# Edge attention: the source logits of heads 2 to 7 read from SBUF instead of PSUM, and broadcast to 128 partitions instead of 125

### What is the reference?

```python
s_u = x @ W_u.T + b_u                       # 625 x 8, by source node
s_v = x @ W_v.T                             # 625 x 8, by destination node
e = s_u[src] + s_v[dst]
e = jnp.where(e >= 0, e, 0.2 * e)
m = jax.ops.segment_max(e, dst, num_segments=n_nodes)
e_exp = jnp.exp(e - m[dst])
denom = jax.ops.segment_sum(e_exp, dst, num_segments=n_nodes)
probs = e_exp / denom[dst]
xh = x.reshape(n_nodes, head_dim, num_heads)
out = jax.ops.segment_sum(xh[src] * probs[:, None, :], dst, num_segments=n_nodes)
```

### What was edited?

`masked` reads the source logits of heads 2 to 7 from `u_wide` in SBUF. It waits there for the broadcast's semaphore instead of `u_full`. ScalarE's `spread` and its six calls go. `u_wide` is declared with 128 partitions, and both broadcasts write 128; the compute instructions still read the first 125 (`TP`).

```diff
-        u_wide = view(arena, 9 * N, TP, NX - 1, N)
+        u_wide = view(arena, 9 * N, 128, NX - 1, N)
...
                     h, t = divmod(i, NT)
-                    dve.wait_ge(u_full, h + 2 if h else 1)
                     if h >= 2:
+                        dve.wait_ge(u_in[h // 3 if h < 4 else 1], 16)
                         dve.wait_ge(bent_ready, i - 2 * NT + 1)
-                    return dve.tensor_tensor_reduce(raw[h % 2][:, t, :], PF[0:TP, 1024:1024 + N], maskb[:, t, :], 1.0, -1.0e28,
+                    else:
+                        dve.wait_ge(u_full, h + 2 if h else 1)
+                    u = u_wide[0:TP, h - 1, :] if h >= 2 else PF[0:TP, 1024:1024 + N]
+                    return dve.tensor_tensor_reduce(raw[h % 2][:, t, :], u, maskb[:, t, :], 1.0, -1.0e28,
                                                     ALU.subtract, ALU.max, umax[h % 2][:, t:t + 1])
...
-                def spread(h):
-
-                    act.wait_ge(shift_ready, h + 1)
-                    if h == 3:
-                        act.wait_ge(u_in[1], 16)
-                    act.activation(PF[0:TP, 1024:1024 + N], u_wide[:, h - 1, :], ACT.Copy).then_inc(u_full, 1)
-
...
-                    u = u_wide[:, h - 1, :] if h else PF[0:TP, 0:N]
+                    u = u_wide[0:TP, h - 1, :] if h else PF[0:TP, 0:N]
...
-                    if (i == 4 or i > NT and i % NT == 2) and i // NT + 2 < NX:
-                        spread(i // NT + 2)
...
-                                 u_rows[h0:h1, :].rearrange("(o h) n -> o (h n)", o=1).broadcast_to([TP, (h1 - h0) * N])
+                                 u_rows[h0:h1, :].rearrange("(o h) n -> o (h n)", o=1).broadcast_to([128, (h1 - h0) * N])
```

### What did one profiled run look like?

How to read it: one execution, slowest core, us unless ns; L and a number is a source line. 1 busy time by engine, 2 the same in 40 slices (tenths; PEclk the granted TensorE clock), 3 DMA queues, 4 the chain that set the end, 5 groups by cost and what they waited for, 6 DMA issues and landing times.

```text
span 918.0 us, 15530 instructions
## 1 busy us (share of the span) xinstructions
PE 855.9 (93%) x5665; PEld 685.1 (75%) x5665; DVE 434.0 (47%) x1401; ACT 281.6 (31%) x628; POOL 183.7 (20%) x193
## 2 busy tenths in 40 slices
PE   6999998899999899899987889999999999999897
PEld 4786656899999777689866778778787665666765
DVE  7889765522222330553367896522435143440623
ACT  4221562222222013333336993323211211115210
POOL 3001000222221200035436784000100300000230
PEclk9999999999999999999999899999999999999999
DMA  8403002388995603239642000343200100312696
GB/s 287 181 2 97 1 1 57 131 333 306 330 331 207 240 1 135 60 125 315 198 155 97 2 2 1 115 164 144 92 1 1 35 1 0 138 37 101 222 377 229
DMA packets 28150, 120.49 MB, mean 131 GB/s; under 512 B 5538, under 2 KB 10174, under 8 KB 20274
## 3 DMA queue, kind: packets, MB, share of 16 engines
q1 hardware_dynamic: 22514, 104.47, 32.1%
q0 software_dynamic: 5280, 14.95, 4.9%
q10 hardware_dynamic: 285, 0.13, 0.1%
HBM read 106.18 MB, written 13.36 MB: 130 GB/s over the span
## 4 chain that ended last, share of the span: by engine, by line
PE 74%; DVE 11%; DMA 6%; issue 4%; ACT 3%; POOL 1%; DVEq 0%; SPq 0%; POOLq 0%; ACTq 0%
PE PS L868 8%; PE PS L501 6%; PE PS L935 5%; PE PS L883 5%; PE PS L513 4%; PE PS L675 4%; PE PS L587 4%; PE PS L919 4%; PE PS L1339 3%; PE PS L467 3%; DMA arena<-flat_rows,route 2%; PE PS L959 2%; DMA arena<-u_rows 2%; PE PS L1010 2%; PE PS L999 2%
## 5 line engine op out<-in xcount | busy, mean ns | idle before, releaser
L467 PE MATMUL PS<-const 128*128 128x128 f32 x682 | 87.3, 279 | 8.0 <-DVE w L2109 2.8
L467 PEld LDWEIGHTS PS<-const 128*128 128x128 f32 x682 | 80.9, 192 | 14.1 <-issue 3.9
L868 PEld LDWEIGHTS PS<-HT,ring 128*128 128x128 f32 x680 | 78.5, 192 | 2.6 <-issue 1.8
L868 PE MATMUL PS<-HT,ring 128*128 128x128 f32 x680 | 79.1, 275 | 1.3 <-ACT HT L2407 0.8
L2834 POOL DMA_INDIRECT slot_rows<-ST,route x41 | 41.4, 1009 | 145.1 <-ACT ST L2555 93.9
L2779 POOL TENSOR_TENSOR col<-col,power 125x4 f32<-125x4 f32 (+4 forms) x14 | 12.5, 896 | 289.1 <-DVE col L1428 210.4
L2007 DVE TENSOR_TENSOR HT<-HT,PS 128x256 f32<-128x256 f32 (+1 forms) x51 | 19.1, 377 | 88.3 <-ACT HT L2544 70.8
L2873 POOL TENSOR_TENSOR arena<-arena,ring 125x625 f32<-125x625 f32 x40 | 55.7, 1425 | 22.0 <-ACT arena L2643 19.1
L883 PE MATMUL PS<-ring,HT 128*128 128x256 f32 x204 | 46.8, 379 | 0.0
L1819 DVE TENSOR_SCALAR HT<-MB 125x628 bf16<-125x628 f16 x106 | 40.1, 378 | 9.9 <-PE PS L675 6.0
L675 PE MATMUL PS<-HT 125*128 125x126 bf16 x530 | 39.1, 230 | 3.7 <-DVE HT L1820 3.7
(11 more groups left out here) (486 smaller groups left out, 1659.7 us busy)
## 6 DMA issues: line engine op xcount, KB each, us to landing
ring<-in_experts SPq DMA_DIRECT2D x17, 1386.0 KB, 6.5
ring<-in_experts SPq DMA_DIRECT2D x17, 768.0 KB, 6.1
ring<-in_experts SPq DMA_DIRECT2D x11, 1026.0 KB, 8.1
arena<-in_experts SPq DMA_DIRECT2D x10, 1024.0 KB, 10.5
ring<-in_experts SPq DMA_DIRECT2D x7, 1024.0 KB, 8.7
arena<-in_experts SPq DMA_DIRECT2D x6, 1026.0 KB, 7.6
arena<-in_gnn SPq DMA_DIRECT2D x5, 1024.0 KB, 5.8
ring<-in_experts SPq DMA_DIRECT2D x8, 513.0 KB, 3.8
```

Of the source, the lines that this page charges most:

```text
L467: pe.matmul(PS[:, bank, at:at + 128], ident, ident, start=True, stop=True)
L868: mm = pe.matmul(PS[:, bank, at:at + SLOTS], both[:, j, k, m * 128:(m + 1) * 128], xs[0][i % 2][:, k, :], start=(k == 0), stop=(k == KD - 1))
```

### How long did it take before?

| | |
|---|---|
| median of three runs | 921.02 us |
| profiled execution, its own time | 919.76 us |
| its span | 918.0 us |
| busy: PE, VectorE, ScalarE, GpSimd | 855.9, 434.0, 281.6, 183.7 us |
| chain that ended last: PE, VectorE, DMA, ScalarE, GpSimd | 74%, 11%, 6%, 3%, 1% |
| of it `DMA arena<-u_rows` | 2% |
| `arena<-u_rows`, the two broadcasts | 610.4 and 1525.9 KB |
| `ring<-in_experts`, 1386.0 KB each, 17 times | median 6.5 us from issue to landing |
| mean granted TensorE clock | 0.992 of full |

### Did it help?

The kernel now needs 1.8% more time.

The changed kernel takes 936.88 us, the median of four runs (935.76 to 939.22), against 920.84 us before: a ratio of 1.0182, 95% interval 1.0152 to 1.0212. It is slower by 16 us.

The account below looks back on a forecast made before the run. The prediction took VectorE's and GpSimd's mutually exclusive SBUF reads to pace the attention: thirty tiles at 61 to 66 us against a 55.9 us span, +5 to +10 us on 920.84, so 928 us, range 912 to 935.

Parts of the forecast that it names:

- the two engines' reads exclude each other: Edge attention: VectorE's maxima with two SBUF inputs and GpSimd's SBUF adds run in turn; if side by side, about 915 us.
- 30 such tiles take 61 to 66 us: Maxima of heads 2 to 7: add plus maximum in turn, 2.0 to 2.2 us a tile, thirty tiles 61 to 66 us.
- the subtraction: Edge attention: 61 to 66 us set against the old span of 55.9 us, removed waits already inside, giving +5 to +10 us.
- both engines were nearly fully loaded and none had slack: Edge attention, 484 to 566 us: GpSimd's adds 55.7, VectorE's maxima and counts 31.2 and 31.8; slack at most tenths per tile.
- the gain of the rest is 4 to 7 us: Edge attention: the broadcast wait gone, with its ScalarE copy and some 2 us of later waits for copies, gains 4 to 7 us.
- The share of the DMA: Logit broadcasts: ScalarE's 3.02 us wait for the second goes, as 128 partitions should take 10 us for 2.1 MB.

### Why was the prediction wrong: the direction and the cause held, the span that it subtracted was misread?

The prediction was 928 us, range 912 to 935; measured were 936.88, slower by 1.8%.

The main cause is contention for reads of SBUF. For 30 of the 40 masked maxima the change moved the second input from PSUM to SBUF, while GpSimd adds two SBUF tiles in the same stage. Such a maximum went from 0.80 to 1.37 us on average, and GpSimd's add from 1.43 to 1.70. With the source alone moved to SBUF the kernel took 933.54 us, a ratio of 1.0128 [1.0088, 1.0167]; with everything changed except the source it took 914.15 us, 0.9922 [0.9893, 0.9952]. With the source in SBUF and memsets in place of GpSimd's adds the maxima were back at 0.80 us, so it is the adds that hold them up. VectorE, which sets the pace of the attention, needed 17.2 us more for its maxima, and the attention took 12.9 us longer.

**That the two engines' reads exclude each other** was right. The trace before could not show it, since none of the maxima or counts of this stage had two SBUF inputs. The Trainium skill, "SBUF — State Buffer" (Who interferes with whom), states that a VectorE instruction with two SBUF inputs contends with a GpSimd instruction that reads SBUF, and not with one that only writes it; both halves agree with these traces (where the adds gave way to memsets within one trace, 1.17 to 1.89 us beside adds and 0.80 beside memsets).

**That 30 such tiles take 61 to 66 us**, an add and a maximum one after the other, was right in size, and partly by luck. They took 499.88 us, the start of the first, to 562.49, the end of the last, 62.6 us:

```profile
561.29 1.20 DVE L2093 CUSTOM_DVE_ANT_0 ring<-arena,MB 125x625 f32<-125x625 f32 x1
```

But the composition was another. Alternating with a maximum, an add takes 1.82 us from its start to the next, not 2.0, and thirty of these would be 55 us. What fills the time is VectorE's own program, a lengthened maximum and a count for every tile: between the first and the last maximum of heads 2 to 7 VectorE was busy 44.1 of 49.6 us before and 61.2 of 62.6 after. In the windows of the kernel after (length, then busy us of PE, PE's weight loads, VectorE, ScalarE, GpSimd, then the granted clock, the share of the DMA engines and GB/s) it is busy for 48.8 of the 50 us from 502.5 to 552.5:

```profile
502.50:518.50 16.00, 9.64 (x81) 8.24 (x83) 15.93 (x25) 7.59 (x10) 12.80 (x7) 0.84 0.01 2
518.50:534.50 16.00, 12.80 (x114) 10.68 (x112) 15.04 (x29) 12.17 (x17) 13.15 (x9) 0.84 0.00 1
534.50:552.50 18.00, 11.75 (x116) 9.83 (x115) 17.86 (x30) 12.34 (x17) 15.89 (x12) 0.86 0.00 1
```

**The step that failed** is the subtraction: "the maxima of heads 2 to 7 now span 491.14 to 547.04, 55.9 us". The maximum at 491.14 us is the first of head 1. VectorE works head by head, five maxima and then two small operations on their results, and VectorE's timeline of the kernel before shows that pair (lines 2098 and 2100) between head 1 and head 2:

```profile
495.50 0.80 DVE L2090 CUSTOM_DVE_ANT_0 ring<-PS,MB 125x625 f32<-125x625 f32 x1
496.22 0.08 DVE L2090 DVE_READ_ACCUMULATOR2_ANT col<- 125x1 f32 x1
496.34 0.17 DVE L2098 SCALAR_TENSOR_TENSOR PS<-col,PS 125x5 f32<-125x5 f32 x1
496.54 0.16 DVE L2100 SCALAR_TENSOR_TENSOR col<-col,PS 125x5 f32<-125x5 f32 x1
496.62 0.80 DVE L2109 TENSOR_TENSOR w<-PS,AT 125x625 f32<-125x625 f32 x1
497.46 0.81 DVE L2090 CUSTOM_DVE_ANT_0 ring<-PS,MB 125x625 f32<-125x625 f32 x1
```

Heads 2 to 7 span 497.46 to 547.04 us, 49.6 us. The same 61 to 66 us less 49.6 would have given +11 to +16 us, 932 to 937. The true difference of the two spans is 62.6 - 49.6 = 13.0 us, and the attention grew by 12.9. The rest of the attention did not change: from its start to the first of these maxima it is 17.08 us before and 16.95 after, from the last of them to its end 19.04 and 19.02.

**That both engines were nearly fully loaded and none had slack** held for a part of the stage only. The adds' 55.7 us and the maxima's and counts' 63.0 are 67% and 76% of the 83 us from 484 to 567. From 516 to 550 us VectorE was busy for 32.4 of 34 us, and there the longer maxima had nowhere to go.

**That the gain of the rest is 4 to 7 us** was right as a whole: with the source back in PSUM the changed kernel gained 7.1 us. The share of the DMA, a wait of 3.0 us on ScalarE, was put too high: the wider broadcasts alone gave a ratio of 0.998 [0.9958, 1.0001], from nothing to 4 us, although they landed in 7.8 us instead of up to 19.6. VectorE's waits for the copies fell by them from 3.5 to 1.8 us. In the changed kernel the gain is swallowed. VectorE's 3.5 us of waits for copies are gone, but its maxima take 40.7 + 7.7 - 31.2 = 17.2 us more; less these 3.5 and 0.7 us less waiting for PE, that is 13.0 us.

**What stays open:** the medians differ by 16.0 us (14.0 to 19.5 by the interval), the attention's two traces by 12.9. The kernel with the SBUF source alone came out 3.3 us below the changed kernel, while their attentions differ by 1.1 us (97.51 against 98.58). With the 13.0 us of the attention alone the kernel would have come out at 934 us, inside the stated range. The profiled executions differ by 19.3 us, of which 2.55 lie ahead of the attention and 3.87 behind it, where both kernels do the same work; but the traces of the kernel before, the wider broadcasts alone, the SBUF source alone and the changed kernel with the source put back also spread there, by 2.4 us ahead and 2.4 behind. No run isolates the remainder.

### What carries over to other kernels?

An input in PSUM can be what keeps VectorE and GpSimd from disturbing each other. Before a VectorE operand moves to SBUF, look at which GpSimd instructions run at the same time and whether they read SBUF; the copy into PSUM that looks wasteful cost 0.7 us a head on ScalarE here, its removal 0.57 us a tile on VectorE. When a new price of a span is set against the old span, name the first and the last instruction of both by head and tile, not by the first row that looks alike.

### What did the runs show of the hardware?

- The exclusion is by whole instructions and goes both ways: a maximum of 0.80 us that starts inside an add ends about 0.7 us behind it (1.17 to 1.89 us in all in head 2 of the changed kernel, 2.11 at most), and an add of 1.29 us between two maxima needs 1.82.
- The same maximum with one input in PSUM and one in SBUF took 0.80 us beside adds, in the kernel before and in the changed one with the source put back, and VectorE's counts, with inputs of the same kinds, stayed at 0.80 beside adds that were slowed to 1.70. It is the second SBUF input that makes the difference.
- A broadcast of 1,526 and one of 610 KB to 125 partitions took 19.6 us together with the DMA engines busy for 0.29 of the time from 484 to 500 us; to 128 partitions they landed after 4.0 and 7.8 us, with a share of 0.39 from 486.5 to 502.5. The Trainium skill, "DMA: Bandwidth & Descriptors" (Why a DMA increments its semaphore by 16 and not by 1), states that a transfer is spread over the largest number of engines up to 16 that divides the slowest dimension of both of its sides. By that rule it is 5 engines for 125 rows and 16 for 128; the share of 0.29 before, near 5 of 16, agrees.
- The granted TensorE clock was 0.84 to 0.86 through 50 us of the slower attention, a mean over stretches at 2.4 and at 1.2 GHz, where PE idled behind VectorE: PE was busy for 0.8 of the 4 us from 506 to 510, and from 510 to 512 the granted clock was 0.50. In the kernel before it was 0.79 from 500 to 516 us and 1.00 in the rest of the attention; with the source back in PSUM it was 1.00 throughout. VectorE's waits for PE did not grow (7.9 us before, 7.2 after), so in the attention the clock follows from the loss and does not explain it.
